# The front of a ternary FFN: one chunk's |w| sum, part of the thresholds and the order of the first products are handed out anew

**Trace summary.** The page is one execution under the profiler, slowest core; times in us unless marked ns, Lnnn a source line. Parts: engine busy times, 40 slices in busy tenths (PEclk is TensorE's granted clock), DMA queues, the critical chain, the costliest instruction groups (busy, mean ns, idle before and its releaser), DMA issues.

```text
span 1066.5 us, 16265 instructions
## 1 busy us (share of the span) xinstructions
PE 1044.8 (98%) x5248; PEld 795.3 (75%) x5248; DVE 646.3 (61%) x1334; ACT 553.8 (52%) x1465; POOL 443.3 (42%) x399
## 2 busy tenths in 40 slices
PE   4999999999999999999999999999999999999999
PEld 3444468878888888888888888888888888874444
DVE  6964632477568747756874775687477568753211
ACT  5434124577456646745664674566467456523310
POOL 1433200573545446353544635354463535223320
PEclk9999999999999999999999999999999999999999
DMA  9221043520402222130222213021221205000001
GB/s 378 107 108 55 10 148 94 185 82 20 129 1 80 53 97 77 24 129 1 80 50 100 73 28 128 1 79 51 99 71 29 79 1 172 32 1 0 0 20 60
DMA packets 36790, 78.16 MB, mean 73 GB/s; under 512 B 2128, under 2 KB 27472, under 8 KB 32624
## 3 DMA queue, kind: packets, MB, share of 16 engines
q1 hardware_dynamic: 36720, 77.28, 22.4%
HBM read 66.52 MB, written 10.75 MB: 72 GB/s over the span
## 4 chain that ended last, share of the span: by engine, by line
PE 95%; DVE 3%; ACT 1%; issue 1%; DMA 1%; POOL 0%; DVEq 0%; ACTq 0%
PE bank_u L1217 33%; PE bank_t L1217 20%; PE bank_g L1272 8%; PE bank_d L467 7%; PE bank_g L304 6%; PE bank_u L304 6%; PE bank_d L1217 6%; PE bank_g L769 4%; PE bank_g L1279 3%; PE bank_t L154 1%; DVE q L261 1%; DMA x<-in_x_in 1%; DVE q L267 1%; ACT q L231 0%; PE bank_u L788 0%
## 5 line engine op out<-in xcount | busy, mean ns | idle before, releaser
L1060 POOL TENSOR_TENSOR rot_sin<-rot_sin,rotary_and_mask 128x512 f32<-128x512 f32 x80 | 105.3, 1318 | 153.3 <-ACT rot_sin L1094 153.3
L1173 DVE SCALAR_TENSOR_TENSOR prob<-bank_d,stats,prob 128x128 f32<-128x128 f32 x384 | 105.6, 341 | 51.2 <-PE bank_d L1217 43.4
L1188 DVE SCALAR_TENSOR_TENSOR z<-bank_g,rinv,z 128x128 f32<-128x128 f32 x256 | 72.0, 343 | 59.3 <-POOL rinv L1077 58.5
L1217 PE MATMUL bank_u<-wo_hi,z_t_hi 128*128 128x512 f32 x256 | 103.0, 402 | 0.0
L1217 PE MATMUL bank_u<-wg_hi,ax_hi 128*128 128x512 f32 x256 | 102.8, 401 | 0.0
L1217 PE MATMUL bank_t<-ax_hi,wq_hi 128*128 128x512 f32 x256 | 101.0, 395 | 0.1
L1217 PE MATMUL bank_u<-wg_hi,ax_lo 128*128 128x512 f32 x256 | 100.0, 391 | 0.0
L1217 PE MATMUL bank_u<-wo_hi,z_t_lo 128*128 128x512 f32 x256 | 100.0, 391 | 0.0
L1217 PE MATMUL bank_t<-ax_hi,wq_lo 128*128 128x512 f32 x256 | 99.7, 390 | 0.0
L1217 PE MATMUL bank_t<-ax_lo,wq_hi 128*128 128x512 f32 x256 | 99.7, 389 | 0.0
L1217 PE MATMUL bank_u<-wg_lo,ax_hi 128*128 128x512 f32 x256 | 99.7, 389 | 0.0
(11 more groups left out here) (151 smaller groups left out, 2518.6 us busy)
## 6 DMA issues: line engine op xcount, KB each, us to landing
g_rows<-g_rows_dram SPq DMA_DIRECT2D x32, 512.0 KB, 5.1
raw_qo<-in_w_q SPq DMA_DIRECT2D x8, 1024.0 KB, 8.0
raw_g<-in_w_g SPq DMA_DIRECT2D x8, 1024.0 KB, 5.0
raw_qo<-in_w_o SPq DMA_DIRECT2D x8, 1024.0 KB, 4.9
ternary<-q SPq DMA_DIRECT2D x3, 1408.0 KB, 5.5
q<-ternary SPq DMA_DIRECT2D x3, 1408.0 KB, 9.1
v_by_head<-v_tiles SPq DMA_DIRECT2D x16, 256.0 KB, 2.3
v<-v_by_head SPq DMA_DIRECT2D x8, 512.0 KB, 5.0
```

The costliest lines, as they stand in the source:

```text
L1060: pool.tensor_tensor(rot_b[:, n % 2, :], rot_b[:, n % 2, :], sin, ALU.mult).then_inc(sin_done.sem, 1)
L1173: last = dve.scalar_tensor_tensor(out=p, in0=s_bank[n % 2][:, h * P:(h + 1) * P], scalar=dt(g, 2 * b + kc, h), in1=p, op0=ALU.mult, op1=AL ...
L1188: last = dve.scalar_tensor_tensor(out=zt, in0=y_bank[:, h * D:(h + 1) * D], scalar=rinv[:, n, h:h + 1], in1=zt, op0=ALU.mult, op1=ALU.mult)
L1217: last = pe.matmul(out, a(k)[i], b(k)[j], start=k == k_range[0] and n == 0, stop=k == k_range[-1] and n == 2)
```

**Old kernel.**

| what | before |
| --- | --- |
| time, median of 3 | 1068.75 us |
| profiled execution: time, span | 1068.59 us, 1066.5 us |
| TensorE busy over the span | 1044.8 us (98%) |
| VectorE, ScalarE, GpSimd busy over the span | 646.3, 553.8, 443.3 us |
| VectorE busy from 40 to 50 us | 9.82 of 10 us |
| ScalarE busy from 40 to 50 us | 5.41 of 10 us |
| ScalarE table loads up to 29 us | 1, of 1.28 us |

**Computes.**

```python
def _bitlinear(x, w):
    scale = jnp.mean(jnp.abs(w))
    q = jnp.round(jnp.clip(w / (scale + EPS), -1.0, 1.0))   # -1, 0 or 1
    return x @ (q * scale).T

def _ffn(x, w_gate, w_up, w_down):                           # 512 -> 1376 -> 512
    return _bitlinear(_bitlinear(x, w_gate) * _bitlinear(x, w_up), w_down)

x = x + 0.5 * _ffn(_layernorm(x), w_gate, w_up, w_down)
x = x + _attention(_layernorm(x), ...)
x = x + 0.5 * _ffn(_layernorm(x), w_gate, w_up, w_down)
```

**Change tried.** The last chunk of the gate matrix is summed by VectorE. The sums are added over chunks and partitions by four matmuls into one PSUM column each, and the thresholds read that column. The first gate tile is compared in four pieces, each of which lets its own matmuls go. Four gate products, using the two down banks as well, precede the first up product. For nine gate tiles and four up tiles ScalarE writes the sign of w + threshold and VectorE needs one pass (is_gt, then min). TensorE multiplies ones by ones in the gaps of the first microseconds. The x load is in two transfers for the first half. The loop of the first half is unrolled, in both FFNs.

```diff
+GATE_LEAD = 4
+LATER_GATES = {1: 7, 2: 8, 4: 9, 5: 10}
+UP_SIGNS = (3, 5, 7, 9)
...
+    def sum_last(self, dve, loaded):
+
+        dve.wait_ge(loaded, 16)
+        c = KT - 1
+        dve.reduce_sum(self.sums[:, 0, c:c + 1], self.raw[0][:, c * FP:(c + 1) * FP], AX,
+                       apply_absolute_value=True).then_inc(self.last_summed, 1)
...
     def broadcast_sums(self, pe, m):
-        pe.wait_ge(self.summed[m], KT)
-        if m == 2:
-            pe.wait_ge(self.total_done, 1)
-        pe.matmul(self.down_bank[m % 2][:, 0:KT], self.ones[:, :], self.sums[:, m, :], start=True,
-                  stop=True).then_inc(self.sum_bcast, 1)
+
+        pe.wait_ge(self.summed[m], KT if m else KT - 1)
+        for c in range(KT):
+            if m == 0 and c == KT - 1:
+                pe.wait_ge(self.last_summed, 1)
+            last = pe.matmul(self.total[:, m:m + 1], self.ones[:, :], self.sums[:, m, c:c + 1], start=c == 0,
+                             stop=c == KT - 1)
+        last.then_inc(self.sum_bcast, 1)
...
+        count = sum(j not in UP_SIGNS for j in range(i + 1)) if m == 1 else i if m == 0 else i + 1
+        dve.wait_ge(self.neg[m].sem, self.neg[m].now(0, count))
...
+    def first_tile(self, dve):
+
+        for k in range(KT):
+            part, raw = self.q[0][:, k, 0:P], self._raw(0)[:, k, 0:P]
+            dve.tensor_scalar(part, raw, self.below[:, 0:1], None, ALU.is_lt).then_inc(self.first_neg, 1)
+            dve.wait_ge(self.first_neg, k + 1)
+            last = dve.scalar_tensor_tensor(out=part, in0=raw, scalar=self.above[:, 0:1], in1=part, op0=ALU.is_gt,
+                                            op1=ALU.subtract)
+            last.then_inc(self.first_q if k < KT - 1 else self.q_done[0].sem, 1)
+
+    def sign(self, act, m, i):
+
+        act.wait_ge(self.thresh, 2 * (m + 1))
+        act.activation(self._part(self.q[m], m, i), self._part(self._raw(m), m, i), ACT.Sign,
+                       bias=self.above[:, m:m + 1]).then_inc(self.sign_done[m], 1)
+
+    def above_sign(self, dve, m, i):
+
+        count = i - 1 if m == 0 else UP_SIGNS.index(i) + 1
+        dve.wait_ge(self.sign_done[m], count)
+        part = self._part(self.q[m], m, i)
+        dve.scalar_tensor_tensor(out=part, in0=self._part(self._raw(m), m, i), scalar=self.above[:, m:m + 1], in1=part,
+                                 op0=ALU.is_gt, op1=ALU.min).then_inc(self.q_done[m].sem, 1)
+
+    def warm(self, pe, count):
+
+        for _ in range(count):
+            pe.matmul(self.down_bank[1][:, 0:P], self.ones[:, :], self.ones[:, :], start=True, stop=True)
...
+        head_gates = self.gate_bank + self.down_bank
+
+        def product(m, s, i, n, bank, ready, cols=slice(0, HALF), k_ready=None):
...
+        def head_gate(i):
+            weights_ready(pe, 0, i)
+            if i >= GATE_LEAD:
+                pe.wait_ge(self.gate_copied.sem, self.gate_copied.now(0, i - GATE_LEAD + 1))
+            product(0, 0, i, i, head_gates[i % GATE_LEAD], self.gate_ready)
+
+        def piece(k):
+            if not self.first:
+                return
+            if k < KT - 1:
+                pe.wait_ge(self.first_q, k + 1)
+            else:
+                weights_ready(pe, 0, 0)
+
+        pe.wait_ge(norm.lo_done.sem, norm.lo_done.now(0, HEADSTART // 2))
+        product(0, 0, 0, 0, head_gates[0], None, slice(0, HALF // 2), piece)
+        pe.wait_ge(norm.lo_done.sem, norm.lo_done.now(0, HEADSTART))
+        product(0, 0, 0, 0, head_gates[0], self.gate_ready, slice(HALF // 2, HALF))
+        for i in range(1, GATE_LEAD):
+            if self.first and i == 2:
                 self.broadcast_sums(pe, 1)
-            product(0, 0, 1, 1, 1, quarter)
-
-        def two(i, n, slots, p):
-            for j in range(2):
-                product(1, 0, i + j, n + j, slots[j])
-                product(0, 0, i + j + 2, n + j + 2, slots[j])
-            norm.transpose(pe, p + HEADSTART, 0, 1)
-
-        def one(i, n, slot):
-            product(1, 0, i, n, slot)
-            if i + 2 < FT:
-                product(0, 0, i + 2, n + 2, slot)
-
+            head_gate(i)
...
+        for i in range(FT):
+            weights_ready(pe, 1, i)
+            pe.wait_ge(self.prod_ready.sem, self.prod_ready.last(0, i + 1))
+            product(1, 0, i, i, self.up_bank[i % 2], self.up_ready)
+            if i + GATE_LEAD < FT:
+                head_gate(i + GATE_LEAD)
+            if i % 2 and i // 2 + HEADSTART < NT:
+                norm.transpose(pe, i // 2 + HEADSTART, 0, 1)
...
+        if self.first:
+            for c in range(KT):
+                self.sum_magnitudes(act, 1, c, up_loaded[c])
+                if c + 2 < GATE_LEAD:
+                    self.sign(act, 0, c + 2)
+            self.sign(act, 0, GATE_LEAD)
+        for n in range(2):
+            copy_gate(n, n, head_gates[n])
+        if self.first:
+            for i in range(GATE_LEAD + 1, GATE_LEAD + 3):
+                self.sign(act, 0, i)
+        for i in range(FT):
+            hi(0, i, i, i % 2)
+            if i + 2 < FT:
+                copy_gate(i + 2, i % 2, head_gates[(i + 2) % GATE_LEAD])
+            if self.first and i + 1 in LATER_GATES:
+                self.sign(act, 0, LATER_GATES[i + 1])
+            if self.first and i + UP_AHEAD + 1 in UP_SIGNS:
+                self.sign(act, 1, i + UP_AHEAD + 1)
+            if i // 2 + HEADSTART < NT:
+                if i % 2 == 0 and self.first:
+                    self.sum_magnitudes(act, 2, i // 2, down_loaded)
+                elif i % 2:
+                    norm.hi(act, i // 2 + HEADSTART, 0)
...
+            if m == 1 and i in UP_SIGNS:
+                self.above_sign(dve, m, i)
+                return
...
-            if i % 2 == 1 and t < NT and self.first:
-                ternary(0, GATE_AHEAD + i // 2)
+            if self.first and i in LATER_GATES:
+                self.above_sign(dve, 0, LATER_GATES[i])
...
+    def head_vector(self, dve, x_loaded, last_loaded):
 
         norm = self.norm
-        norm.stats(dve, 0)
-        norm.stats(dve, 1)
+        for t in range(2):
+            dve.wait_ge(x_loaded[0], 16)
+            norm.stats(dve, t)
         for t in range(HEADSTART):
             norm.normalize(dve, t, t, 0)
             if t + 2 < HEADSTART:
+                dve.wait_ge(x_loaded[1], 16)
                 norm.stats(dve, t + 2)
             if t >= 2:
                 norm.lo(dve, t - 2, t - 2)
-        for t in range(HEADSTART - 2, HEADSTART):
-            norm.lo(dve, t, t)
+        self.sum_last(dve, last_loaded)
+        norm.lo(dve, HEADSTART - 2, HEADSTART - 2)
...
+            sp.dma_start(x[:, 2 * n:2 * n + 2, :], x_in[:, 2 * n:2 * n + 2, :]).then_inc(x_loaded[n], 16)
...
+            if t < KT - 1:
+                ffn.sum_magnitudes(act, 0, t, w_loaded[0][t])
             ffn.norm.hi(act, t, t)
...
+        ffn.head_vector(dve, x_loaded, w_loaded[0][KT - 1])
         ffn.thresholds(dve, 0)
-
-        def ternary(m, tiles):
-            for i in tiles:
-                ffn.is_below(dve, m, i)
-            for i in tiles:
-                ffn.is_above(dve, m, i)
-
-
-        ternary(0, (0,))
-        ternary(0, (1, 2))
-        ternary(0, (3, 4))
+        ffn.first_tile(dve)
+        ffn.norm.lo(dve, HEADSTART - 1, HEADSTART - 1)
+        ffn.is_below(dve, 0, 1)
+        ffn.is_above(dve, 0, 1)
+        for i in range(2, GATE_LEAD + 1):
+            ffn.above_sign(dve, 0, i)
         ffn.thresholds(dve, 1)
-        ternary(1, (0,))
-        ternary(0, range(5, GATE_AHEAD))
-        ternary(1, range(1, UP_AHEAD))
-        dve.wait_ge(x_loaded[1], 16)
+        for i in range(UP_AHEAD):
+            ffn.is_below(dve, 1, i)
+            ffn.is_above(dve, 1, i)
+            ffn.above_sign(dve, 0, GATE_LEAD + 1 + i)
+        dve.wait_ge(x_loaded[2], 16)
         ffn.inner_vector(dve)
...
+        pe.wait_ge(ones_ready, 1)
+        ffn.warm(pe, 12)
         pe.wait_ge(const_loaded, 16)
-        pe.wait_ge(ones_ready, 1)
         for t in range(HEADSTART):
             ffn.norm.transpose(pe, t, t, 0)
+            ffn.warm(pe, 2 if t < HEADSTART - 1 else 6)
+        pe.wait_ge(ffn.norm.lo_done.sem, ffn.norm.lo_done.now(0, 2))
         ffn.broadcast_sums(pe, 0)
+        ffn.warm(pe, 4)
```

More of the change, by code:

```diff
@@ L212, in __init__ @@
             self.raw = [place(f"raw{m}", [P, KT * FP], F32, RAW + m * MAT) for m in range(3)]
-            self.sums, self.total = sb("sums", [P, 3, KT]), sb("total", [P, 3])
+            self.sums, self.total = sb("sums", [P, 3, KT]), banks["t"][1]
             self.above, self.below, self.mean = sb("above", [P, 3]), sb("below", [P, 3]), sb("mean", [P, 4])
+            self.last_summed, self.first_neg, self.first_q = map(sem, ("last_summed", "first_neg", "first_q"))
+            self.sign_done = [sem(f"sign{m}_done") for m in range(2)]
             self.summed = [sem(f"summed{m}") for m in range(3)]
@@ L217, in __init__ @@
             self.q_done = [sig(f"q{m}_done") for m in range(3)]
```

(133 more changed lines are left out.)

**Outcome.** About level: a run takes 0.24% less time than it did.

The changed kernel took 1067.15 us (median of 20, 1065.15 to 1067.69) against 1068.84 us for the kernel before in the same comparison (median of 20, 1068.45 to 1071.48); the ratio is 0.9976 (95% interval 0.9970 to 0.9982).

| executions | number | us | mean granted clock of TensorE |
| --- | --- | --- | --- |
| changed, first group | 8 of 20 | 1065.15 to 1065.88 | 1.000 (0.998 in two) |
| changed, second group | 12 of 20 | 1067.08 to 1067.69 | 0.997 (0.998 in one) |
| before, above 1070 us | 3 of 20 | 1071.03 to 1071.48 | not listed for these runs |

A forecast was written before the change was run, and what follows sets the result against it. It took TensorE to bound the first FFN's second half and VectorE's ternary weights the stretch before; about 6 us off there, less half a microsecond for clock and handovers, gave 1063.1 us, range 1061.5 to 1065.3.

The forecast's parts named there:

- the front: Start of the first FFN: first two gate products end at about 21.8 instead of 24.0 us, third starts at about 22.4.
- the second token half: Second half of the first FFN: starts at about 59 us instead of 65.18.
- clock and handovers: Allowance over the whole kernel: half a microsecond taken off the gain of about 6 us.
- keep their length: After the first half: second half, attention and second FFN are TensorE's and do not change in length.
- The end of the first two gate products: Start of the first FFN: at about 21.8 us instead of 24.0, with TensorE starting at about 16.6.
- ScalarE's sum of the last w_up chunk: Start of the first FFN: starts at 20.33 us, takes about 1.4, holds gate three until about 22.4.
- The first up product no longer waits: First half of the first FFN: four gates ahead remove the wait; 20 products and four transpose sets take 36 to 37 us.
- VectorE is not the bound on average any more: First half of the first FFN: fewer is_below passes put VectorE well below TensorE's 7.3 us for two tiles.
- a table load for Sign: ScalarE in the FFN: some twelve table switches hold gate_copied and the weights, about 1076 us; chance of slower 0.03.

**Why the prediction was wrong.**

The forecast was 1063.1 us with a range of 1061.5 to 1065.3, some 5.7 us below the kernel before; measured were 1067.15 us, 1.7 us below. The direction held, the size did not, and the time lies outside the range. The miss of 4.05 us has two parts. The larger one, and the main cause of the small gain, is the front: the second token half was to start at about 59 us and started at 61.93, 2.9 us later, where the forecast had allowed half a microsecond for clock and handovers. This alone leads out of the range: with the pause described next filled, so that little is lost to the clock, the kernel took 1065.49 us. The second part is 1.7 us of clock, lost behind the front. The measured 1.7 us are thus a gain of 3.3 us in the front, less what the clock took in most executions.

**The part behind the front: the clock behind a pause that the change does not touch.** The forecast took it that the second token half, attention and the second FFN keep their length. They do not in 12 of 20 executions of the changed kernel (1067.08 to 1067.69 us; the other eight 1065.15 to 1065.88). Where attention computes its first scores, TensorE waits 2.25 us for VectorE's low part of q, in the old kernel and the new one alike. In a profiled execution of 1067.27 us, with more products of ones in the front, the granted clock falls to half (1.2 instead of 2.4 GHz) about 0.5 us behind that pause, matmuls of 512 columns go from 0.23 to 0.43 us apart from 221.9 to about 225.3 us, and 1.64 us are lost; the front of that execution was at full clock. With seven matmuls of ones in the pause the changed kernel took 1065.49 us, 1.66 us less than its 1067.15, and none of its five executions was in the slower group. The kernel before seems to lose time there more rarely: 13 of its 57 executions were above 1070 us, and with the pause filled none of 11 was, while its median stayed (1068.97 us). No execution of it above 1070 us was profiled. So 1.7 us of the front's gain are lost in the median because the slower executions are more than half of the changed kernel's and under a quarter of the old one's. Why the fall should come more often behind a pause of the same length is not shown; the pause arrives 3.3 us earlier.

One thing stays open, as no execution of the unaltered changed kernel was profiled in its slower group. Its mean clock there is 0.997 in eleven of twelve, while the fall behind the pause, some 3.4 us at half clock, makes 0.998 by itself. So either a second fall that costs little comes on top (two executions of the faster group and two of the five with the pause filled have 0.998 and lose at most 0.4 us), or the fall is one in the front instead: in a profile of the kernel with single matmuls for two of the sums the front was at half clock for 6.8 us, which makes 0.997 and cost 1.64 us as well. Against the front alone stand the five executions with the pause filled, none of them slow (a chance of 1% at odds of 12 in 20), and the kernel with more ones, whose front was at full clock in the profile and which was slow in ten of eleven executions, nine of them at 0.998.

The Trainium skill, in TensorE: Matmul & The Clock Gate, section Part 1: The HAM clock gate (the "warmup" mystery), says that the granted clock has two states on one busy core, half and full, that recent activity decides between them, and that the moment of the change differs from run to run. The runs agree: 0.50 and 1.00 are the levels seen, and behind the same pause of 2.25 us the clock falls in two traces of variants of the changed kernel and stays full in the traces of the changed kernel and of the kernel before.

**The front gave 3.3 us, not 6.** In the profiled executions the second half starts at 61.93 instead of 65.18 us; about 59 was forecast. The terms that were mis-sized:

- The end of the first two gate products was put at 21.8 and came at about 22.4 us. VectorE's four pieces of the first tile start 0.58 us apart, and the first matmul went at 17.18 instead of 16.6 us. About 0.55 us. An earlier end would have gained little by itself: ScalarE's sum of the last w_up chunk, put at 20.33 to 21.7 us, ran from 21.02 to 22.48, behind two of the new signs, and the third gate product waits for it too.
- The sums of w_up and w_down over the partitions were treated as nearly free. They were written as four matmuls of one column each, and each loads the full matrix of ones, in two loads of 0.19 us: 1.05 and 0.79 us of TensorE in the chain. With one matmul of four columns and a sum on VectorE they took 0.12 us each, 1.6 us less for the two. The forecast had 0.6 us between the second gate product and the third and nothing for the sum of w_down, so about 1.2 us were missing in it.
- "The first up product no longer waits" was right (it starts at 27.06 straight behind the fourth gate product), but two later products do: at 47.45 for a gate tile's comparison, which VectorE does behind the up tile, the low part and the normalization of the same step, and at 59.24 for an up tile's, which VectorE does behind a multiplication that had waited 0.90 us for ScalarE's copy of a gate tile. By starts of matmuls TensorE lost 0.7 and 0.45 us. VectorE is not the bound on average any more (8.47 us busy of 10, after 9.82), as forecast, but ScalarE has become busier (7.24 of 10 us, after 5.41), and the order of the work on the two engines still ends two waits. This is read from the trace; no run changes that order.

0.55, about 1.2 and 1.15 us make up the 2.9 us between 59 and 61.93.

**What was right.** The first product came earlier, at 17.18 instead of 18.52 us, and at full rate. Without the products of ones, the first products ran at half rate to about 23 us, the second half started at 63.30 instead of 61.93 us and the kernel took 1067.50 us (median). The full clock in the front is not certain with them either: in the profiled execution of the kernel with single matmuls for two of the sums it was at 0.62 between 15 and 24 us, and the first two gate products ended 1.64 us later.

**What was feared and did not come.** The forecast named a table load for Sign between the Abs and Copy calls, some twelve in all and about 1076 us. (Twelve loads of 1.28 us are 15.4 us, so the sum would have been about 1078.) The groups of ScalarE in the changed kernel, 0 to 110 us (line, engine, operation, names, shapes, count, busy us, mean ns, idle before):

```profile
L295 ACT ACTIVATE q<-raw,above_ffn 128x512 f16<-128x512 f32 x13 | 8.9, 711 | 0.0
...
L235 ACT ACT_TABLE_LOAD x1 | 1.3, 1283 | 1.0 <-PEq L1469 1.0
```

Thirteen signs at 0.71 us ran on the one load, which starts at 1.0 us. The Trainium skill, in ScalarE: Activation LUTs, section Table sets: the hidden batching unit, says that tables come in named sets of many functions and that a load is needed only on a change of set; the one load in the trace agrees.

**What to carry to other kernels.**

List the pauses of TensorE behind the stretch that a change shortens, not only those in it. A pause of 2.25 us that left the clock alone in one profile cost 1.64 us in the profile of a variant, and with seven cheap matmuls of ones in it the executions stood within 0.45 us of each other. Look at the spread of the times before taking the profiled one for the median: here the profile showed 1065.6 us and the median was 1067.2.

And count a weight load for every matmul, however few columns it has. Four one-column products with a 128x128 matrix of ones held the chain for 0.79 to 1.05 us where one product of four columns held it for 0.12.

**What was not expected of the hardware.**

A stall of 2.25 us between dense stretches was followed by a fall of the granted clock to half in two traces, and the fall came after work had restarted, 0.3 to 0.6 us behind the first matmul. In the other traces with the same stall the clock stayed full. Filling more of the front with ones did not help: ten of eleven executions were at 1066.9 us or more, nine of them with a mean clock of 0.998, while their front, in the one profiled, was at full clock. What decides which executions are struck was not found.
